# Projecting all eight half batches of an attention and expert kernel at its beginning, and storing the first rows from three pieces part by part

**Profile.** One profiled execution on the slowest core, in us unless ns is written; L12 is line 12 of the kernel. 1 busy time (PEld: TensorE's weight loads), 2 busy tenths in 40 slices (PEclk: granted clock), 3 DMA queues, 4 the chain that ended last, 5 costly groups with the idle time before them and its releaser, 6 DMA issues.

```text
span 1139.2 us, 20652 instructions
## 1 busy us (share of the span) xinstructions
PE 1050.0 (92%) x6443; PEld 465.9 (41%) x6443; DVE 908.0 (80%) x2466; ACT 685.6 (60%) x1046; POOL 371.6 (33%) x794
## 2 busy tenths in 40 slices
PE   3589999999999999999999999999999999979980
PEld 2022223333333333333333222222232999979980
DVE  4578888888888889888888888888883777756665
ACT  2016766666667666666666666666669655545544
POOL 5101111333333433333333222223332455523333
PEclk9559999999999999999999999999999999989995
DMA  3861121113212211212221111112003444434436
GB/s 112 210 199 32 33 56 46 37 37 85 53 42 49 67 37 38 74 37 54 52 65 40 39 37 38 38 43 57 11 8 110 153 163 155 157 132 164 154 108 222
DMA packets 57543, 92.40 MB, mean 81 GB/s; under 512 B 12390, under 2 KB 34534, under 8 KB 55126
## 3 DMA queue, kind: packets, MB, share of 16 engines
q1 hardware_dynamic: 50492, 79.38, 25.0%
q0 software_dynamic: 4464, 9.45, 2.6%
q10 hardware_dynamic: 2480, 2.24, 0.7%
HBM read 48.68 MB, written 18.37 MB: 59 GB/s over the span
## 4 chain that ended last, share of the span: by engine, by line
PE 84%; DVE 9%; DMA 2%; issue 2%; SPq 1%; ACT 1%; POOL 1%; ACTq 0%; DVEq 0%
PE block_ps L395 24%; PE acc L420 22%; PE score L409 17%; PE score L550 10%; DVE block_max L759 5%; PE acc L560 2%; PE block_ps L560 2%; PE misc L428 1%; PE misc L386 1%; PE misc L437 1%; PE block_ps L542 1%; DVE stats L1076 1%; DVE probs L1035 1%; DMA spare<-in_xT 1%; DMA k_mem<-k_dram 1%
## 5 line engine op out<-in xcount | busy, mean ns | idle before, releaser
L759 DVE TENSOR_REDUCE block_max<-block_ps 128x1 f32<-128x512 f32 x1024 | 666.2, 683 | 115.7 <-PE block_ps L395 110.6
L663 ACT ACTIVATE probs<-score 128x1024 f32<-128x1024 f32 x512 | 501.4, 1022 | 276.1 <-PE score L409 276.0
L420 PE MATMUL acc<-probs,v_grp 128*9 128x512 f32 x2048 | 268.6, 596 | 0.0
L395 PE MATMUL block_ps<-k_mem,q_mem 72*128 72x512 bf16 x512 | 203.1, 410 | 28.7 <-DMA k_mem<-k_dram 19.2
L395 PE MATMUL block_ps<-spare,q_mem 72*128 72x512 bf16 x512 | 190.4, 384 | 5.1
L409 PE MATMUL score<-q_mem,k_mem 75*128 75x512 bf16 x512 | 154.9, 384 | 0.0
L409 PE MATMUL score<-q_mem,spare 75*128 75x512 bf16 x512 | 151.5, 379 | 0.3 <-ACT probs L663 0.2
L395 PEld LDWEIGHTS block_ps<-k_mem,q_mem 72*128 72x128 bf16 x512 | 48.8, 99 | 229.6 <-DVE block_max L759 203.0
L395 PEld LDWEIGHTS block_ps<-spare,q_mem 72*128 72x128 bf16 x512 | 48.2, 98 | 200.3 <-DVE block_max L759 195.1
L550 PE MATMUL score<-xT_s,k_mem 128*128 128x128 f32 x952 | 120.5, 278 | 2.5 <-issue 2.2
L550 PEld LDWEIGHTS score<-xT_s,k_mem 128*128 128x128 f32 x952 | 113.0, 193 | 5.3 <-issue 4.4
(11 more groups left out here) (170 smaller groups left out, 1022.3 us busy)
## 6 DMA issues: line engine op xcount, KB each, us to landing
k_mem<-wb SPq DMA_DIRECT2D x48, 324.0 KB
q_mem<-q_dram SPq DMA_DIRECT2D x32, 288.0 KB
k_mem<-k_dram SPq DMA_DIRECT2D x48, 192.0 KB
spare<-k_dram SPq DMA_DIRECT2D x48, 192.0 KB
x_s<-x_disp SPq DMA_DIRECT2D x71, 65.0 KB
spare<-y_disp SPq DMA_DIRECT2D x8, 512.0 KB, 6.9
q_mem<-wb SPq DMA_DIRECT2D x12, 324.0 KB
x_all<-wb SPq DMA_DIRECT2D x11, 324.0 KB
```

Source lines behind the costliest of these rows:

```text
L395: nc.tensor.matmul(block_ps[n][:, :], q_rows[slot][0:ROWS, q:q + P], k_rows[slot][0:ROWS, h, n * HALF:(n + 1) * HALF], start=True, stop=Tr ...
L420: ins = nc.tensor.matmul(acc[32 * h:32 * h + VW, :], v_grp[slot][:, kt, h, :], probs[:, kt % 2, h, :], start=(kt == 0), stop=(kt == KT - 1 ...
L663: nc.scalar.activation(probs[:, kt % 2, 2 * pr:2 * pr + 2, :], score[pr][:, :, :], ACT.Exp, scale=SCALE).then_inc(exp_done[pr], 1)
L759: nc.vector.tensor_reduce(block_max[:, odd, i % 2, i // 2:i // 2 + 1], block_ps[i % 2][:, :], AX.X, ALU.max).then_inc(s["max_done"], 1)
```

**Timings so far.**

| what | before |
|---|---|
| time, median of 3 runs | 1139.47 us (1139.25 to 1139.66) |
| the profiled execution | 1140.91 us, span 1139.2 us |
| PE (TensorE) busy | 1050.0 us, 92% of the span |
| DVE (VectorE) busy | 908.0 us, 80% |
| ACT (ScalarE) busy | 685.6 us, 60% |
| POOL (GpSimd) busy | 371.6 us, 33% |
| share of the chain of waits | PE 84%, DVE 9%, DMA 2%, issue 2% |

**Reference program.**

```python
def attention(x, w_q, s_q, b_q, w_k, s_k, b_k, w_v, s_v, b_v, w_o, s_o, b_o):
    tlin = lambda x, w, s, b: jnp.einsum('bsh,oh->bso', x, w) * s + b
    q = split_heads(tlin(x, w_q, s_q, b_q))
    k = split_heads(tlin(x, w_k, s_k, b_k))
    v = split_heads(tlin(x, w_v, s_v, b_v))
    scores = jnp.einsum('bhqd,bhkd->bhqk', q, k) / jnp.sqrt(jnp.float32(8))
    ctx = jnp.einsum('bhqk,bhkd->bhqd', jax.nn.softmax(scores, axis=-1), v)
    return tlin(join_heads(ctx), w_o, s_o, b_o)
x = layernorm(x + attention(x, ...))
x = layernorm(x + top_2_of_8_experts(x, ...))     # silu(x W1 + b1) * (x W2 + b2), then W3
```

**Modification.** All eight half batches are projected at the beginning, as 16 pieces (k or q of a half batch); q, k and v are kept in on-chip memory, and the pieces are split later from the kept values, the first two on VectorE and the rest on GpSimd: pieces 2 to 7 ahead of the units, 8 to 15 two to a unit in the first macro. The first rows wait for three pieces (both halves of k, the first of q), whose parts are stored one by one as each is ready. The loads are cut into eight pieces and spread over two queues. Before the units start, 8 blocks of unit 1 are done in place of 16, and unit 0 does five blocks in each step in place of four. The loads of the tokens and of the expert weights move behind the first units, and the last rows of each expert are written by GpSimd instead of SyncE.

```diff
...
 MACROS = 8
-LEAD = 3
+HALVES = 2 * B
 LAG = 1
 ROW_SLOTS = 4
-V_BUFS = 3
+V_HELD = 28
+FIRST_CHUNKS, AHEAD_FIRST = 8, 8
+CHUNKS = [(2 * (c // 4) + (c % 2), 1 - c % 4 // 2) for c in range(16)]
 MAX_BLOCKS = GH * (HALF // P) * 2
...
+        xT_all = spare[:, 0:T]
+        held = wb[:, :, :].rearrange("p e w -> p (e w)"), w1[:, :, :].rearrange("p e f -> p (e f)")
+        dump_row = held[0][:, 8 * HALF:8 * HALF + E * XW].rearrange("p (e w) -> p e w", e=E)
+        exact = [held[c // 8][:, c % 8 * HALF:(c % 8 + 1) * HALF] for c in range(len(CHUNKS))]
+        more_parts = probs[:, :, :, :].rearrange("p a h t -> p (a h t)").bitcast(BF16)
+        chunk_parts = [more_parts[:, c * PARTS * HALF:(c + 1) * PARTS * HALF].rearrange("p (i t) -> p i t", i=PARTS) if c < 5
+                       else parts[:, c % 2, :, :] for c in range(len(CHUNKS))]
+
...
+        first_plan = [[(1 + n // MAX_BLOCKS, n % MAX_BLOCKS) for n in range(AHEAD_FIRST + 5 * kt, AHEAD_FIRST + 5 * kt + 5)]
+                      for kt in range(KT)]
...
+        def pool_parts_at(c, step):
+
+            return step + 1 if c == 2 else 3 + 4 * (c - 3) + step + 2
...
-            run(0, True, False, False, False, opening=True)
-            for lo, hi, proj, epi, first, last in (
-                    (LAG, LAG + 1, True, True, True, False),
-                    (LAG + 1, MACROS - LEAD, True, True, False, False),
-                    (MACROS - LEAD, MACROS - 1, False, True, False, False), (MACROS - 1, MACROS, False, True, False, True)):
-                for m in range(lo, hi):
-                    run(m, proj, epi, first, last)
+            run(0, False, False, False, opening=True)
+            for m in range(LAG, MACROS):
+                run(m, True, m == LAG, m == MACROS - 1)
...
+            sp.dma_start(w_in[:, 1, :], wkT).then_inc(s["ld_w1"], 16)
 
             def load_xT(it):
-                sp.wait_ge(s["proj_done"], 4 * it)
...
-
-            def store_parts(it, parts=parts):
-
-                sp.wait_ge(s["part_steps"], (it + 1) * 4 * PART_STEPS)
+                sp.dma_start(xT_all[:, it * HALF:(it + 1) * HALF], xT[:, it * HALF:(it + 1) * HALF]).then_inc(s[f"ld_xT{it}"], 16)
+
+            load_xT(1)
+            sp.dma_start(w_in[:, 0, :], wqT).then_inc(s["ld_w0"], 16)
+            sp.dma_start(w_in[:, 2, :], wvT).then_inc(s["ld_w2"], 16)
+            for it in range(2, HALVES):
+                load_xT(it)
+            sp.dma_start(w_in[:, 3, :], woT).then_inc(s["ld_w3"], 16)
...
+            def store_chunk(c):
+
+                it, n = CHUNKS[c]
...
                 for i in range(PARTS):
-                    sp.dma_start(q_dram[bass.ds(b, 1), i, :, bass.ds(half, 1), :, :].rearrange("b d n h q -> (b n h) d q"),
-                                 parts[:, 0, i, :]).then_inc(s["parts_out"], 16)
-                    sp.dma_start(k_dram[bass.ds(b, 1), :, i, :, bass.ds(half * HALF, HALF)].rearrange("b d h t -> (b h) d t"),
-                                 parts[:, 1, i, :]).then_inc(s["parts_out"], 16)
-
-            def load_rows(m, uu, stored):
-
-                sp.wait_ge(s["parts_out"], stored * PARTS_DMAS * 16)
+                    if i == 0 and c < 3:
+                        sp.wait_ge(s["top_parts"], c + 1)
+                    elif c < 2:
+                        sp.wait_ge(s["dve_parts"], 3 * c + i + 1)
+                    else:
+                        sp.wait_ge(s["pool_parts"], pool_parts_at(c, i))
+                    if n == 0:
+                        to = q_dram[b:b + 1, i, :, half:half + 1, :, :].rearrange("b d n h q -> (b n h) d q")
+                    else:
+                        to = k_dram[b:b + 1, :, i, :, half * HALF:(half + 1) * HALF].rearrange("b d h t -> (b h) d t")
+                    sp.dma_start(to, chunk_parts[c][:, i, :]).then_inc(stored[c % 2], 16)
...
-            for it in range(2):
-                store_parts(it, parts_first[it])
+            for c in range(3):
+                store_chunk(c)
             sp.wait_ge(s["consts_k"], 2)
-            for uu in range(2):
-                load_rows(0, uu, 2)
-            store_parts(2, parts_first[2])
-            sp.wait_ge(s["dump_sent"], 16)
-            sp.wait_ge(s["parts_out"], LEAD * PARTS_DMAS * 16)
-            for uu in range(2, 4):
-                sp.dma_start(k_rows[uu][ROWS:KROWS, :, :], k_rows[0][ROWS:KROWS, :, :]).then_inc(rows_ready[uu], 16)
-                load_rows(0, uu, 2)
+            all_stored(3)
+            load_rows(0, 0)
+            store_chunk(3)
+            load_rows(0, 1)
+            for c in range(4, FIRST_CHUNKS):
+                store_chunk(c)
+                if c < 6:
+                    at = c - 2
+                    sp.dma_start(k_rows[at][ROWS:KROWS, :, :], k_rows[0][ROWS:KROWS, :, :]).then_inc(rows_ready[at], 16)
+                    load_rows(0, at)
             load_max(0, 0)
...
-            def macro(m, rows, proj, more):
+
+            def macro(m, rows):
                 for uu in range(4):
-                    if uu == 3 and proj:
-                        if more:
-                            load_xT(m + LEAD + 1)
-                        store_parts(m + LEAD)
+                    if m == 0:
+                        for c in (FIRST_CHUNKS + 2 * uu, FIRST_CHUNKS + 2 * uu + 1):
+                            store_chunk(c)
                     if rows or uu < 3:
                         load_max(4 * m + uu + 1, (uu + 1) % 4)
                     if rows:
+                        if m == 0:
+                            all_stored(FIRST_CHUNKS + 2 * uu + 2)
                         sp.wait_ge(score_ready[1], (4 * m + uu + 1) * KT)
-                        load_rows(m + 1, uu, m + LEAD if proj else 2 * B)
...
+                    if (m, uu) == (0, 2):
+                        sp.dma_start(x_all[:, :, :], x.rearrange("(t p) h -> p t h", p=P)).then_inc(s["ld_x"], 16)
+                    if (m, uu) == (1, 2):
+                        sp.wait_ge(s["dump_sent"], 16)
+                        sp.dma_start(w1[:, :, :], W1.rearrange("e d f -> d e f")).then_inc(s["ld_ffn"], 16)
+                    if (m, uu) == (2, 2):
+                        sp.dma_start(wb[:, :, 0:DFF], W2.rearrange("e d f -> d e f")).then_inc(s["ld_ffn"], 16)
...
+            for m in range(MACROS):
+                macro(m, m < MACROS - 1)
...
-            def end_rows():
-
-                sp.wait_ge(s["pad_steps"], 3)
-                for e in range(E):
-                    row = sp.value_load(pad_i[0:1, e:e + 1], min_val=e * REGION, max_val=e * REGION + T)
-                    sp.dma_start(x_disp[bass.ds(row, P), :], pad_row[:, e, :]).then_inc(s["pad_sent"], 16)
...
-            def project_first(it):
-
-                q_bank, k_bank, v_bank = score[it % 2][:, 0, :], score[it % 2][:, 1, :], (misc, block_ps[0])[it % 2]
-                if it >= 2:
-                    pe.wait_ge(s["qk_kept"], (it - 1) * 8 + 1)
-                    pe.wait_ge(s["v_kept"], (it - 1) * 4 + 1)
-                xt = xT_first[:, it * HALF:(it + 1) * HALF]
-                nc.tensor.matmul(q_bank, w_in[:, 0, :], xt, start=True, stop=True)
-                nc.tensor.matmul(k_bank, w_in[:, 1, :], xt, start=True, stop=True).then_inc(s["proj_done"], 2)
+            def project(c):
+
+                it, n = CHUNKS[c]
+                pe.wait_ge(s[f"ld_w{n}"], 16)
+                pe.wait_ge(s[f"ld_xT{it}"], 16)
+                if c >= 4:
+                    pe.wait_ge(s["qk_kept"], c - 3)
+                nc.tensor.matmul(score[c % 4 // 2][:, c % 2, :], w_in[:, n, :], xT_all[:, it * HALF:(it + 1) * HALF],
+                                 start=True, stop=True).then_inc(s["proj_done"], 1)
+
+            def project_v(it):
+
+                bank = (misc, block_ps[0], block_ps[1])[it % 3]
+                if it == 0:
+                    pe.wait_ge(s["ld_w2"], 16)
+                if it >= 3:
+                    pe.wait_ge(s["v_kept"], (it - 2) * 4 + 1)
                 for rr in range(4):
-                    ins = nc.tensor.matmul(v_bank[:, rr * P:(rr + 1) * P], xt[:, rr * P:(rr + 1) * P], w_in[:, 2, :],
+                    at = it * HALF + rr * P
+                    ins = nc.tensor.matmul(bank[:, rr * P:(rr + 1) * P], xT_all[:, at:at + P], w_in[:, 2, :],
                                            start=True, stop=True)
-                ins.then_inc(s["proj_done"], 2)
-
-            pe.wait_ge(s["ld_w"], 5 * 16)
-            for it in range(LEAD):
-                project_first(it)
-            pe.wait_ge(s["v_kept"], LEAD * 4 + 1)
-            pe.wait_ge(s["qk_kept"], LEAD * 8 + 1)
+                ins.then_inc(s["vproj_done"], 1)
+
+            for it in range(0, HALVES, 2):
+                for c in range(2 * it, 2 * it + 4):
+                    project(c)
+                for n in range(2):
+                    project_v(it + n)
+            pe.wait_ge(s["ld_w3"], 16)
...
-            for i in range(MAX_BLOCKS // 2):
+            for i in range(AHEAD_FIRST):
```

(200 more changed lines are left out.)

97 lines of the change are left out of this document (20 added, 77 removed).

**Predicted.** Opening bound by TensorE idle until its first rows land, then by VectorE's 0.69 us a block; units by TensorE, VectorE close behind. Sum 12 + 5.5 - 2.5 + 4.5 = 19.5 us, so 1120 us, range 1112 to 1128.

**After the run.** Change in run time: -1.5%.

| | before | after |
|---|---|---|
| time, median | 1139.36 us (1138.22 to 1139.66, 4 runs) | 1121.53 us (1118.71 to 1125.07, 4 runs) |
| profiled execution: time, span | 1140.91, 1139.2 us | 1125.07, 1123.4 us |
| PE busy | 1050.0 us (92%) | 1056.5 us (94%) |
| DVE busy | 908.0 us | 903.5 us |
| chain: PE, DVE, SPq | 84%, 9%, 1% | 82%, 10%, 2% |

The ratio is 0.9847 with a 95% interval of 0.9815 to 0.9879: the change makes the kernel 17.8 us faster. The executions after the change spread over 6.4 us, and the profiled one, from which all rows of the changed kernel come, is the slowest of the four.

The account below looks back on a forecast made before the run.

Parts of the forecast that it names:

- The moved row writes: Expert steps: the moved writes of the experts' last rows were taken as zero in the sum.
- Eight blocks fewer ahead: Opening: saves 8 x 0.69 = 5.5 us; unit 0 carries these blocks, five to a step, giving back 2.5 us.
- The first block 12 us earlier: Opening: third piece ends near 16.5, first load issued at 19, first block near 27.5, about 12 us earlier.
- Units without projection: Attention units: 25.36 us without projection against 25.57 with one; twenty such units give 4 to 5 us.
- The strongest other side: First block waits until 39 us, GpSimd's splits delay maxima by 6.5 us four times: 1158 us; chance of slower 0.05.

**Why the total came out near 1120 us while three of its terms were wrong.**

The change made the kernel 17.8 us faster, 1139.36 to 1121.53 us, where 1120 was predicted. The sum was right by luck, because errors cancelled: in the profiled executions two terms fell short of the forecast by 12.6 us together, and one that was put at zero brought 8.5. The measured causes are these: moving the writes of the experts' last rows from SyncE to GpSimd brings 7.7 us (with this part alone the kernel before went from 1138.75 to 1131.09 us); the first block of scores starts 8.3 us earlier; with the projections out of the attention units these bring 4.7 us; and doing eight blocks fewer ahead of the units (the blocks of scores from which the next unit takes its maxima; unit 0, the first, does them now), which was to save 3 us net, costs about 4. The first and the last were measured by runs that change that part alone, the other two are read from the traces.

**The moved row writes were put at zero: wrong, and the largest single part measured alone.** The prediction looked at the opening and the units and took this part as nothing. Before the change SyncE wrote the eight rows one behind the other in front of the load for expert step 40. The trace of the kernel before showed what that cost, first in SyncE's timeline (start, length, line, what is issued):

```profile
996.20 0.34 SPq L356 DMA_DIRECT2D x_s<-x_disp  x1
...
998.46 8.04 SPq L338 DMA_DIRECT2D x_disp<-q_mem  x8
1007.82 0.35 SPq L356 DMA_DIRECT2D x_s<-x_disp  x1
```

and then in GpSimd's, with the idle time before each scatter:

```profile
1003.66 0.96 POOL L1291 DMA_INDIRECT y_disp<-y_s,dest_s  x1 [2.25 <-DVE y_s L1048]
...
1014.15 0.96 POOL L1291 DMA_INDIRECT y_disp<-y_s,dest_s  x1 [9.53 <-DVE y_s L1048]
```

No step was loaded for 11.6 us (996.20 to 1007.82), while 2.79 us is the commonest time of a step, and the loads that had been issued ahead did not cover the gap: two scatters stand 10.49 us apart, 7.7 more than usual. With the writes put back on SyncE the changed kernel took 1128.13 us for 1121.53 and had a gap of 11.04. GpSimd has room for them: in the changed kernel it issues one row behind each scatter, 0.57 us, and still waits for VectorE (its timeline):

```profile
1000.92 0.98 POOL L1300 DMA_INDIRECT y_disp<-y_s,dest_s  x1 [0.98 <-DVE y_s L1044]
1001.91 0.58 POOL L1296 DMA_DIRECT2D x_disp<-q_mem  x1
1003.71 0.98 POOL L1300 DMA_INDIRECT y_disp<-y_s,dest_s  x1 [1.23 <-DVE y_s L1044]
```

The Trainium skill, "DMA: Bandwidth & Descriptors", section "Issuing engines are not separate DMA queues", says that starting DMAs on another engine saves only the sequencer's time to initiate them, "which is usually small relative to the DMA itself". The trace agrees that it is the sequencer's time, and disagrees on small: a write held SyncE for 1.1 us, of which the DMA instruction took 0.33 and most of the rest was the reading of its row number, beside 1.6 us from issue to landing; and the 8.04 us of all eight stood in front of the next load.

**Eight blocks fewer ahead: the saving in the opening was right, the price in unit 0 was mis-sized, 2.5 us forecast and about 11 measured.** The opening became 6.1 us shorter beside the earlier start, near the 5.5 forecast. But from the first score to the second step of unit 1 the changed kernel needs 45.66 us, the kernel before 34.28. The forecast priced five blocks at VectorE's 0.69 us each, 3.45 us a step, and left out TensorE and its clock. Even at the full level of the clock (2.4 GHz) a step of unit 0 with five blocks takes 3.8 us, where one with four takes 3.13 (90.86 to 93.99 us in the kernel before), so eight of them cost an estimated 5.3 us, nearly all that the opening saved. At the half level (1.2 GHz) a five-block step takes 6.3 us, and the rest of the price goes with the longer time at that level: in the changed kernel the full level came back 28 us after the first score, in the kernel before 11 us after it. With sixteen blocks ahead and four to a step again, the rest of the change kept, the kernel took 1117.66 us, 3.9 less than the whole change, and the clock came back 14.5 us after the first score.

The size of this price varies with the execution. About 11 us is that of the profiled one, the slowest of four (1125.07 us). By the medians it is an estimated 9.7 us: the kernel with sixteen blocks ahead took 3.9 us less although its opening is 5.8 us longer (35.63 for 29.87 from the first block to the first score). Two executions of the whole change had a mean clock of 0.967 for the 0.963 of the profiled one and took 1118.71 and 1119.89 us, little more than the 1117.66; no trace shows where they spent less time at the half level.

The Trainium skill, "TensorE: Matmul & The Clock Gate", section "What's actually happening", says that the throttled state is the default and activity releases it. The traces agree only in part. The clock fell while TensorE stood idle for its first rows (the kernel before) or its blocks waited for VectorE (the changed kernel), and it rose inside unit 0, where TensorE is the bound. But with extra matmuls in the opening TensorE was busy without a gap from 36 to 84 us, and the clock stayed at 0.50 throughout (two traces).

Why it rose so late in the changed kernel is not settled. With four blocks to a step it came back 10 to 15 us after the first score (three traces: the kernel before, the same with the row writes moved, and the changed kernel with sixteen blocks ahead), with five after 28 to 35 us (three traces: the changed kernel, the same with the row writes on SyncE, and with the biases loaded first). In those five-block steps TensorE was busy in 93 to 94% of the time, with a wait of 0.36 us or more for VectorE in each, and in 96 to 97% with four. But no run changed these waits alone, and in the two traces with extra matmuls in the opening the clock came back 9 us after the first score, with five blocks to a step.

**The first block 12 us earlier: 8.3 measured; three durations were each too short.** The third piece was estimated to leave GpSimd at 16.5 us and left at 18.63: ScalarE, which waited for a bias that landed 7.8 us after its issue while the tokens were being loaded, handed it over 1.6 us after GpSimd was free, and GpSimd's operations took 1.41 and 0.95 us beside VectorE's, where 1.16 and 0.61 are its times in the later pieces. The Trainium skill, "GPSIMD Engine Reference", section "1. Specifications", names SBUF interfaces shared with VectorE; the trace agrees, since one subtraction of VectorE in the same stretch took 1.53 us for the usual 0.69. From the issue of the row load to the first block 9.8 us passed, where 8.5 had been read from before. And the projections of all eight half batches, forecast to end near 26 us, let the first block go only when the last v was kept at 31 us: TensorE worked on them from 10.92 to 29.62 us with no gap above 0.31 us. With the biases loaded first, ScalarE began 2.1 us sooner and the first block still started at 31.07 us, held by the row load: both chains end at the same time, so shortening one brings nothing. The step that the forecast left out of the row load's chain is SyncE, which issues the stores one behind the other, 0.64 us apart. In the changed kernel the third piece's three stores follow those of VectorE's second piece without a pause, the last at 18.80 us; with the biases first GpSimd had ended the third piece at 16.94 us, and its last store was still issued only at 18.18, directly behind the two before it.

**Units without projection: right.** 4 to 5 us were forecast from 25.57 and 25.36 us a unit. From the second step of unit 1 to the expert steps the changed kernel gained 4.7 us, and its units last 25.37 us (25.00 for 25.37 in the three units after the first). No run changed the projections alone, but the stretch lasts 778.5 to 778.6 us in all six traces with the projections at the beginning, and 783.1 to 783.2 in the two with projections in the units. The three matmuls of a projection cost such a unit 0.2 us, far less than the 1.0 us of their own records, and this was readable only from the distance between equal landmarks of neighbouring units.

**The strongest other side came only in a small part.** The first block was feared to wait until 39 us for projecting and keeping all eight half batches; it did wait for them, but until 31. GpSimd's two splits in each of the first four units delay no maximum that the chain shows: the units after unit 0 gained as forecast.

**What to carry to other kernels.**

Read what every moved line cost where it stood, also in stretches that the change is not about: a queue that issues loads ahead is blocked by anything issued in front of them, and a gap in an otherwise even beat of steps is the price. When work is moved into a stretch, price it on every engine that it occupies there, and at the clock that the stretch has. And where two chains end together, count on the later one, not on the one that was shortened.

**What the runs showed of the hardware.**

The granted clock of the same instructions is not fixed. With extra matmuls in the opening three executions had a mean of 0.987 to 0.988 and took 1109.3 to 1111.8 us, and three had 0.959 to 0.960 and took 1139.5 to 1143.7 us; in the two of these with a trace the clock fell to 0.50 at about 33 us and stayed there for 60 us, 48 of which TensorE was busy without a gap. The changed kernel itself varied from 1118.7 us at a mean clock of 0.967 to 1125.1 at 0.963, and with the row writes on SyncE from 1124.8 at 0.968 to 1136.4 at 0.956, while with four blocks to a step and sixteen ahead four executions lay within 2.2 us (0.966 to 0.968).
